# Delta attention: a new order of the vector, scalar and tensor work within a chunk

**Profile.** One profiled execution on the slowest core, in us unless ns is written; L12 is line 12 of the kernel. 1 busy time (PEld: TensorE's weight loads), 2 busy tenths in 40 slices (PEclk: granted clock), 3 DMA queues, 4 the chain that ended last, 5 costly groups with the idle time before them and its releaser, 6 DMA issues. The chain is left out here.

```text
span 4195.7 us, 141734 instructions
## 1 busy us (share of the span) xinstructions
PE 3367.9 (80%) x62854; PEld 2563.7 (61%) x62854; DVE 2628.1 (63%) x5780; ACT 1434.2 (34%) x3221; POOL 918.7 (22%) x1018
## 2 busy tenths in 40 slices
PE   7843999985888888888888888888888888736777
PEld 4633999973665666566665666566566655524555
DVE  6843000014677767776677777776777677757887
ACT  1111122212444444444444444444444444421111
POOL 2225222211222222222322232223222222100000
PEclk9965999997999998988899999989999999868989
DMA  2153666642000000000000000000000000010000
GB/s 60 46 185 127 183 183 181 184 126 76 9 7 7 6 10 7 7 6 6 11 7 7 6 11 7 7 6 10 7 7 6 10 7 5 4 40 12 21 22 13
DMA packets 101423, 172.44 MB, mean 41 GB/s; under 512 B 15128, under 2 KB 75160, under 8 KB 100752
## 3 DMA queue, kind: packets, MB, share of 16 engines
q1 hardware_dynamic: 72592, 127.75, 9.3%
q0 software_dynamic: 19824, 23.03, 3.7%
q10 hardware_dynamic: 8400, 12.58, 0.9%
HBM read 125.35 MB, written 40.05 MB: 39 GB/s over the span
## 5 line engine op out<-in xcount | busy, mean ns | idle before, releaser
L960 POOL TENSOR_TENSOR da_M<-da_M,da_decay 128x512 f32<-128x512 f32 x256 | 275.6, 1108 | 712.8 <-DVE da_prev_end L1075 388.5
L1265 ACT COPY da_Ub<-da_U 32x256 f32<-32x256 f32 x1024 | 412.0, 402 | 17.2
L1100 DVE TENSOR_TENSOR da_eGn<-da_eGn,da_z 128x30 f32<-128x30 f32 (+14 forms) x960 | 352.6, 367 | 32.9
L1099 DVE TENSOR_TENSOR da_z<-da_eGn 128x30 f32<-128x30 f32 (+14 forms) x960 | 348.6, 363 | 27.6
L643 DVE TENSOR_SCALAR moe_y<-moe_ps_dn,moe_zs 128x256 f32<-128x256 f32 x71 | 34.4, 484 | 508.2 <-PE moe_ps_dn L769 508.2
L1546 PE MATMUL da_C<-da_Ub,da_Km 128*64 128x256 f32 x2048 | 305.0, 420 | 13.0 <-DVE da_M L1123 5.8
L759 PEld LDWEIGHTS moe_ps_up<-moe_zsT,moe_up 128*128 128x128 f32 x2272 | 267.2, 193 | 5.4 <-ACT moe_zsT L676 1.8
L759 PE MATMUL moe_ps_up<-moe_zsT,moe_up 128*128 128x128 f32 x2272 | 267.8, 277 | 1.2 <-ACT moe_zsT L676 1.2
L1378 PE MATMUL da_unit<-da_wx,da_xnT 128*128 128x512 f32 x512 | 254.8, 622 | 16.7 <-ACT da_xnT L1211 14.8
L1385 PE MATMUL da_unit<-da_xnT,da_wx 128*128 128x128 f32 x2048 | 249.5, 282 | 11.2 <-ACT da_eGn L1250 10.9
L769 PE MATMUL moe_ps_dn<-moe_down,moe_hT 128*128 x1136 | 256.8, 379 | 0.0
(11 more groups left out here) (287 smaller groups left out, 7042.5 us busy)
## 6 DMA issues: line engine op xcount, KB each, us to landing
moe_up<-in_upT SPq DMA_DIRECT2D x71, 1024.0 KB
moe_zs<-moe_slots SPq DMA_DIRECT2D x71, 129.0 KB
moe_down<-in_downT ACTq DMA_DIRECT2D x8, 1024.0 KB, 12.0
la_x<-in_x SPq DMA_DIRECT2D x16, 256.0 KB, 4.0
stream<-la_y SPq DMA_DIRECT2D x32, 128.0 KB, 2.3
moe_x<-stream SPq DMA_DIRECT2D x8, 512.0 KB
da_x<-moe_acc SPq DMA_DIRECT2D x128, 32.0 KB, 2.0
stream<-da_xz SPq DMA_DIRECT2D x128, 32.0 KB, 1.6
```

The lines of the kernel that those rows point to most:

```text
L960: ins = nc.gpsimd.tensor_tensor(st_, st_, decay[:, par, rec, 2 * g:2 * g + 2].rearrange("p a b -> p (a b)").unsqueeze(2).to_broadcast([P, ...
L1099: c.link(tt(t, Xm[:, s + 1:C, s:s + 1].to_broadcast([P, below, s]), Xm[:, s:s + 1, 0:s].to_broadcast([P, below, s]), ALU.mult))
L1100: c.link(tt(Xm[:, s + 1:C, 0:s], Xm[:, s + 1:C, 0:s], t, ALU.add))
L1265: ins = nc.scalar.copy(Ub[rows_of(b), :, :, b, :], U[rows_of(b), rec])
```

**Starting point.**

| what | value |
|---|---|
| median of three runs | 4183.02 us |
| profiled execution, time | 4197.53 us |
| profiled execution, span | 4195.7 us |
| busy in the span: TensorE, VectorE, ScalarE, GpSimd | 3367.9, 2628.1, 1434.2, 918.7 us |
| TensorE busy in the stretch 1200 to 3600 us | 2025.28 us |
| VectorE, ScalarE busy in that stretch | 1745.33, 1057.82 us |
| one steady trip of the delta attention (28 trips from 1227.6 to 3596.6 us) | 84.6 us |

**Computes.**

```python
xn = (x - mu) / jnp.sqrt(var + LN_EPS) * ln_w + ln_b
q, k, v = xn @ Wq.T, xn @ Wk.T, xn @ Wv.T             # each (B, T, 16 heads, 64)
alpha, aR = sigmoid(xn @ Wa.T + ba), sigmoid(xn @ WaR.T + baR)
beta, gamma = sigmoid(xn @ Wb.T + bb), sigmoid(xn @ Wg.T + bg)
def step(carry, inp):
    S, R = carry
    kn = k_t / jnp.maximum(norm(k_t), 1e-12)
    pred = einsum('bhji,bhj->bhi', S, kn)
    r = jnp.clip(v_t - pred, -1, 1)
    S = a_t[..., None] * S
    S = S + b_t * kn[..., None] * (v_t - einsum('bhd,bhde->bhe', kn, S))[..., None, :]
    o = einsum('bhji,bhj->bhi', S, q_t)
    R = aR_t[..., None] * R
    R = R + g_t * kn[..., None] * (r - einsum('bhd,bhde->bhe', kn, R))[..., None, :]
    return (S, R), o + einsum('bhji,bhj->bhi', R, q_t)
out = os @ Wo.T + residual
```

**Change tried.**

- VectorE: the norms of the keys come directly behind the clipping of group 0; the masking of group 2's Gram products (`gram_out(n, pn, 2)`) comes ahead of group 1's clipping; the last part of the norm (`norm_last`) moves from before group 1's clipping to before `gram_out(n, pn, 0)`.
- TensorE and ScalarE: parts 1 and 2 of the second growth factor swap places. On TensorE the transpose of the normed rows (`turn_x`) and with it the rates come where the first half of the values stood, and that half comes behind the last rates. Their waits for the shared PSUM bank are changed to suit.
- ScalarE: both halves of the values are evicted late in the trip, the first ahead of the logarithms; a one-column exponential (`exponents_next`) is the last piece of a trip.
- The semaphores left from an earlier stage are cleared once more at the start of the stage, since there is one more of them in use.

```diff
-        GROWN = ((0, 1, 2), (1, 2, 0))
+        GROWN = ((0, 1, 2), (2, 1, 0))
...
@@ -906,6 +906,8 @@
                 for b in range(B):
                     sp_.dma_start(x[b * C:(b + 1) * C, :], chunk_rows(x_in, i, b)).then_inc(x_loaded, 16)
 
+            for sem in consts["stale"]:
+                sp_.sem_clear(sem)
             load_x(0)
             loads = [(ident[:], consts["ident"]), (mhalf[:], consts["mhalf"]), (cum[:], consts["cum"]), (sel[:], consts["ends"]), (mask[:], consts["mask"]),
                      (lnw[:], rows_(w["ln_w"])), (lnb[:], rows_(w["ln_b"])),
@@ -1133,24 +1135,22 @@
                     products(n, pn, 0, 1)
                 if state:
                     clipped(i, par, 0)
+                if prepare:
+                    norms_of_keys(n)
+                if state:
                     update(i, 0, 0)
                 if norm:
                     norm_second(i + 2)
                 if prepare:
-                    norms_of_keys(n)
                     gates(n)
                 if state:
                     state_rows(i, 1)
                     update(i, 0, 1)
                 if prepare:
                     products(n, pn, 1, 1)
-                if norm:
-                    norm_last(i + 2)
+                    gram_out(n, pn, 2)
                 if state:
                     clipped(i, par, 1)
-                if prepare:
-                    gram_out(n, pn, 2)
-                if state:
                     update(i, 1, 0)
                 if prepare:
                     products(n, pn, 0, 0)
@@ -1162,6 +1162,9 @@
                     gram_out(n, pn, 3)
                     decays(pn, 0)
                     decays(pn, 1)
+                if norm:
+                    norm_last(i + 2)
+                if prepare:
                     gram_out(n, pn, 0)
                 if state:
                     clipped(i, par, 2)
@@ -1274,6 +1277,10 @@
                 bank = un[:, (2, 2, 0, 0)[g]]
                 nc.scalar.copy(oT[:, 2 * g:2 * g + 2, :], bank[:, 0:2 * P].rearrange("p (h t) -> p h t", t=P)).then_inc(oT_ready, 1)
 
+            def exponents_next(n):
+                need(act, warmed, n)
+                nc.scalar.activation(spare[:], mhalf[:], ACT.Exp).then_inc(warmed, 1)
+
             def result(i):
                 need(act, out_psum, i + 1)
                 need(act, added, i * (16 * B))
@@ -1301,8 +1308,8 @@
                     result(i - 1)
                 if prepare:
                     gate_exp(n)
+                    growth(n, 1, 2)
                     growth(n, 1, 1)
-                    growth(n, 1, 2)
                 if state:
                     solved(i, 0, 1)
                 if prepare:
@@ -1320,13 +1327,10 @@
                     turned_keys(n, 0)
                 if state:
                     outputs(i, 2)
-                if prepare:
-                    values(n, 0)
-                if state:
-                    turned_outputs(i, 2)
                 if norm:
                     copy_xT(i + 2, par)
                 if state:
+                    turned_outputs(i, 2)
                     solved(i, 3, 0)
                 if norm:
                     for u in range(3):
@@ -1335,14 +1339,18 @@
                     solved(i, 3, 1)
                 if norm:
                     rate_exp(i + 2, 3)
+                if prepare:
+                    turned_keys(n, 1)
+                    values(n, 0)
+                if norm:
                     rate_log(i + 2)
-                if prepare:
-                    turned_keys(n, 1)
+                if state:
+                    outputs(i, 3)
+                if prepare:
                     values(n, 1)
-                if state:
-                    outputs(i, 3)
-                if prepare:
                     turned_keys(n, 2)
+                if norm:
+                    exponents_next(i + 1)
 
             act.wait_ge(loaded, 16 * LOADS)
             act.wait_ge(cleared, 1)
@@ -1360,7 +1368,7 @@
 
             def turn_x(n):
                 need(pe, xn_ready, n + 1)
-                need(pe, v_ready, (n - 1) * 2 + 1)
+                need(pe, gram_done, once(n - 1, 3))
                 for kk in range(KD):
                     ins = nc.tensor.transpose(un[:, 1, kk * P:(kk + 1) * P], xn[:, kk * P:(kk + 1) * P], ident[:])
                 ins.then_inc(xT_psum, 1)
@@ -1395,13 +1403,13 @@
 
             def values(n, par, half):
                 if half == 0:
-                    need(pe, gram_done, once(n, 3))
-                    need(pe, wr_ready, (n - 1) * NG + 2)
-                else:
                     if exists(n + 1):
                         need(pe, a_ready, (n + 1) * 4 + 3)
                     else:
-                        need(pe, v_ready, n * 2 + 1)
+                        need(pe, gram_done, once(n, 3))
+                    need(pe, wr_ready, (n - 1) * NG + 2)
+                else:
+                    need(pe, v_ready, n * 2 + 1)
                     need(pe, wr_ready, (n - 1) * NG + 4)
                 for kk in range(KD):
                     ins = mm(un[:, 1], xnT[:, par, kk, :], wx[:, kk, 4, half * 512:(half + 1) * 512], start=(kk == 0), stop=(kk == KD - 1))
@@ -1654,14 +1662,13 @@
                 if state:
                     state_update(i, 2, 1)
                     state_predicted(i, par, 3)
-                if prepare:
-                    values(n, pn, 0)
+                if norm:
+                    turn_x(i + 2)
                 if state:
                     turned_outputs(i, 2)
                     solve(i, 3, 0)
                     state_outputs(i, par, 3)
                 if norm:
-                    turn_x(i + 2)
                     rates(i + 2, par, 0)
                 if state:
                     inner_predicted(i, par, 3)
@@ -1678,11 +1685,12 @@
                     rates(i + 2, par, 3)
                 if prepare:
                     turned_keys(n, 1)
+                    values(n, pn, 0)
+                if state:
+                    inner_outputs(i, par, 3, 1)
+                if prepare:
+                    state_rows(n, pn, 0)
                     values(n, pn, 1)
-                if state:
-                    inner_outputs(i, par, 3, 1)
-                if prepare:
-                    state_rows(n, pn, 0)
                     turned_keys(n, 2)
                 if state:
                     state_update(i, 3, 1)
```

More of the change, by code:

```diff
@@ L844, in delta_attention @@
         bg = m.sb("bg", [P, 2 * H]); nsig = m.sb("nsig", [P, 2 * H]); ssm = m.sb("ssm", [P, H]); kinv = m.sb("kinv", [P, H]); k2 = m.sb("k2", [P, H])
-        norm = m.sb("norm", [P, 2, H]); cc = m.sb("cc", [P, C]); ncT = m.sb("ncT", [P, C])
+        norm = m.sb("norm", [P, 2, H]); spare = m.sb("spare", [P, 1]); cc = m.sb("cc", [P, C]); ncT = m.sb("ncT", [P, C])
         A = m.psum("A", 1024); Bp = m.psum("B", 1024); Cp = m.psum("C"); unit = m.psum("unit", 1536)
@@ L849, in delta_attention @@
                  "tt_ready chain pool_chain cleared w_psum w_ready u_psum u_ready ub_ready p_psum wr_ready ds_psum s_updated dr_psum r_updated "
-                 "o_psum o_ready scaled oT_psum oT_ready out_psum out_ready added").split()
+                 "o_psum o_ready scaled oT_psum oT_ready out_psum out_ready added warmed").split()
         (loaded, x_loaded, var_ready, rstd_ready, z_ready, xz_ready, xz_stored, xn_ready, xT_psum, xT_ready, a_psum, a_ready, sp_ready, k_psum, k_ready, q_psum, q_ready,
@@ L853, in delta_attention @@
          tt_ready, chain, pool_chain, cleared, w_psum, w_ready, u_psum, u_ready, ub_ready, p_psum, wr_ready, ds_psum, s_updated, dr_psum, r_updated,
-         o_psum, o_ready, scaled, oT_psum, oT_ready, out_psum, out_ready, added) = [m.sem(n) for n in names]
+         o_psum, o_ready, scaled, oT_psum, oT_ready, out_psum, out_ready, added, warmed) = [m.sem(n) for n in names]
         sq = eG[:, 1, 0:DI].rearrange("p (h t) -> p h t", t=P)
@@ L1337, in period @@
                     rate_exp(i + 2, 3)
-                    rate_log(i + 2)
                 if prepare:
                     turned_keys(n, 1)
-                    values(n, 1)
+                    values(n, 0)
+                if norm:
+                    rate_log(i + 2)
                 if state:
@@ L1344, in period @@
                 if prepare:
+                    values(n, 1)
                     turned_keys(n, 2)
+                if norm:
+                    exponents_next(i + 1)
             act.wait_ge(loaded, 16 * LOADS)
@@ L1680, in period @@
                     turned_keys(n, 1)
-                    values(n, pn, 1)
+                    values(n, pn, 0)
                 if state:
@@ L1685, in period @@
                     state_rows(n, pn, 0)
+                    values(n, pn, 1)
                     turned_keys(n, 2)
```

**After the run.** Faster: a run takes 4.2% less time than it did.

| | before | after |
|---|---|---|
| median | 4184.64 us (4182.57 to 4189.29, 4 runs) | 4006.78 us (4004.34 to 4010.3, 4 runs) |
| ratio | | 0.9581, 95% interval 0.9567 to 0.9595 |
| span of the profiled execution | 4195.7 us | 4005.4 us |
| one steady trip of the delta attention | 84.6 us | 78.7 us |
| granted clock, 1200 to 3500 us | 0.91 | 0.97 |

The trip of after is worked out like that of before, from the 28 trips between the first and the last reading of the key norms in its stretch, 1202.3 and 3405.3 us. The profiled execution of the kernel before took 4197.53 us, 13 us more than the median, so its trips are some 0.4 us longer than those of a median execution.

The account below looks back on a forecast made before the run. TensorE's list of work, with its waits, was taken to bound the delta attention. Three terms gave 4.35 us a trip, 135 us in 31 trips; less a fifth, 110 us, so 4073 us, between 4040 and 4120 us.

Parts of the forecast that it names:

- may fall when its work is denser: TensorE's granted clock, averaging 0.92, may fall; with small waits opening elsewhere, a fifth comes off 135 us, leaving 110 us.
- three waits: In the delta attention, norms wait, Gram products' wait and table load together give 4.35 us a trip, 135 us in 31.
- The wait for the key norms: TensorE's growth matmuls wait 2.26 us a trip; this goes, ScalarE gives some back, leaving a gain of 1.8 us.
- The wait of group 3's Gram products: TensorE waits 1.68 us for VectorE's mask of group 2; with the masking first this goes, counted at 1.65 us.
- The third term: ScalarE's 1.28 us table load before the growth exponential moves into idle time; keys start about 0.9 us earlier.
- bringing the rates forward gains nothing more: Rates placed earlier in a trip add no gain, since VectorE's substitution holds their biases.
- The way to a slower kernel: Late values wait for ScalarE; growth and keys slip 5 us a trip, giving about 4203 us; chance of slower 0.04.

**Why the prediction was wrong in size, and on the clock in sign.**

The change reordered three things in each of 31 trips of the delta attention. It was forecast to save 135 us in waits, less a fifth, 110 us; it saved 178 us, from 4184.64 to 4006.78 us.

**The main cause.** TensorE's clock rose with the new order, where the forecast let it fall, and so its own work took less time. Over 28 steady trips with the same matmuls, a trip held 71.4 us of TensorE's work before and 67.8 us after, and 13.2 us of idle time before and 10.8 us after. So 3.6 us of the 5.9 us that a trip lost are faster work, and 2.4 us are idle time. The granted clock in the steady stretch rose from 0.91 to 0.97, that is, half speed (1.2 GHz) fell from 18% to 6% of the time, 15 us to under 5 us of a trip. In the kernel before, TensorE waits 2.3 us for the key norms, and the clock behind that wait is 0.59; in the changed kernel there is no wait and it is 1.00. The clock behind the reading of the norms was under 0.8 in 26 of 29 trips before, and in none of 29 after. That the clock is a cause and no by-product was shown by filling two of the waits of the kernel before with matmuls whose result is overwritten: no wait was made to end sooner, and yet the kernel took 4149.51 us against 4180.41, 31 us less, at a clock of 0.95. The Trainium skill, in "TensorE: Matmul & The Clock Gate", Part 1, says that "the default state is throttled, and activity releases the throttle"; by that rule filling the waits should raise the clock, and the runs agree, with 0.95 against 0.91.

**The step that failed: the clock "may fall when its work is denser", so a fifth was taken off.** The forecast added up three waits to 135 us and took off a fifth, for a lower clock and for small waits that open elsewhere. Small waits did open, 0.85 and 0.86 us a trip for ScalarE, and the net idle time fell by 2.4 us a trip, less than the 3.5 us forecast. But the clock went up, and TensorE's work at the higher clock took 3.6 us a trip less, a term that the forecast didn't have. Of the miss of 68 us the discount is 25 us; the other 43 us lie beyond the sum of all three waits.

**The wait for the key norms: counted at 1.8 us a trip, measured at 2.1.** With the norms read directly behind the clipping and part 2 of the growth first, and nothing else, the kernel took 4115.08 us against 4180.41, 65 us. The wait went as forecast, and so did the give-back by ScalarE's gate exponential, whose wait did not move (4.04 us before, 4.03 after). But that the size came out near the forecast is in part luck: in the steady trips of this run TensorE's idle time is only 0.7 us a trip less than before (12.5 against 13.2 us), while its work takes 1.5 us less (69.9 against 71.4 us). On average over the steady trips, ScalarE copies group 1's first solve 12.75 us behind the result in the kernel before, 11.45 us with the waits filled, and 10.39 us with the norms read first. So 1.3 of the 2.4 us up to there are what the fill gets by the clock alone, and the remaining 1.1 us need the new order.

**The wait of group 3's Gram products: counted at 1.65 us, measured at 1.3.** With group 2's mask put ahead of the clipping and the last norm put later, and nothing else, the kernel took 4140.38 us against 4180.41, 40 us. The trips have 0.7 us less idle time and 0.8 us less work. The last norm did fit into idle time. With both parts the substitution was to start 3.4 us earlier; on average it starts 35.0 us behind ScalarE's copy of the result in the kernel before and 31.5 us behind it in the changed one, 3.5 us earlier.

**The third term, a second step that failed: counted at 0.9 us for the table load, measured at 1.8 us for that part, in the main by other causes.** With the rates ahead of the values, the values copied late and the early table load, and nothing else, the kernel took 4125.43 us against 4180.41, 55 us. The early table load gives about 0.3 us a trip, a size that the runs hardly tell from nothing: without it the changed kernel took 4016.19 us against 4006.78, with intervals that overlap. A larger share comes from what the prediction dismissed: "bringing the rates forward gains nothing more, as VectorE's substitution holds their biases". The biases are held by the substitution, but the substitution was itself held up, by GpSimd. In the kernel before, GpSimd scaled the first values right behind their early eviction, beside substitution steps that took 0.63 and 0.65 us where they take 0.33 and 0.35 alone. With only GpSimd's scaling put later the kernel before took 4159.76 us against 4181.84, 22 us. The Trainium skill, in "SBUF — State Buffer", section "SBUF: two separate sides", says that a VectorE instruction with two inputs in SBUF and a GpSimd instruction that reads SBUF contend for one pair of ports; the durations agree, and the changed kernel's late values remove just that overlap. What is left of the 55 us, some 20, was not isolated. The changed kernel copies the outputs about 1 us sooner, ahead of values and keys instead of behind them, and the growth matmuls behind them no longer meet a low clock: it was under 0.95 in them in 19 of 28 trips before, in none of 29 with this part alone, and in 13 of 28 with only GpSimd's scaling put later, so some of those 22 us can be the clock's too.

**The sum.** The parts alone give 65 + 40 + 55 = 160 us, not 135, and together 178 us. The last 18 us are at the edge of the uncertainty. If they are real, the result matmuls are one place for them: the clock was under 0.95 in them in 16 of 27 trips before, in 18 of 28 with the order of the norms changed alone, and in 7 of 29 with the whole change. In a single trip they took 5.39 us at a clock of 0.69 before and 3.70 us at 1.00 after. How many of the 178 us the clock causes in all is open: 31 us are shown with two waits filled, the 3.6 us a trip of faster work are read from two traces and not from a test, and the waits that were not filled were not tested.

**The way to a slower kernel** was that the late values hold up TensorE. They do, by 0.86 us a trip, but the wait for the outputs that stood there, 1.84 us in the trip shown, went in exchange.

**What to carry to other kernels.**

Where the granted clock is under 1.00 in the work right behind a wait of TensorE, the wait costs not only its idle time but also slower work: here ten growth matmuls took 1.87 us behind the wait and 1.36 us with the wait filled. Matmuls put into the wait are a quick test of how much that is worth. Compare TensorE's busy time for the same matmuls before and after, and not only its waits. Before writing that an engine "holds" a path, look at the durations of its own instructions: equal shapes with times of 0.35 and 0.65 us can mean that another engine, here GpSimd, is in the way. And the load that was moved forward here saved at most the idle time ahead of it, not its own length of 1.28 us.

**What the runs showed of the hardware that was not expected.**

- The clock drops to half behind waits of TensorE of only 1.8 to 2.3 us in a stretch with other small gaps; TensorE was busy for 2.25 of the 4.50 us ahead of one drop. With matmuls put into that wait the clock behind it was 1.00 in all 29 trips, where it had been under 0.8 in 26 of 29.
- The clock can also be low with no wait just ahead: in the result matmuls it was so in 16 of 27 trips, though TensorE had been busy without a gap for the 4 us before them, at the end with 16 matmuls of only two columns in 1.95 us. Which of the work ahead brings this about was not tested.
- More matmuls made the kernel 31 us faster (ratio 0.9934, 0.9912 to 0.9956).
- A VectorE product of 128x150 took 1.10 us beside GpSimd's state decay and its neighbour of the same size 0.31 us, nearly all of it before GpSimd began.
